# Kept input, sums in 128 columns and a new order on GpSimd in an attention and feed-forward kernel

## Chip, cores and metric

One core of one Trainium2 chip. The metric is device time of one execution in microseconds (us), the median over several runs. The kernel is written by hand for five engines (TensorE, VectorE, ScalarE, GpSimd and SyncE's DMA queue, called SP here), each with its own list of instructions in program order and semaphores between them.

## What is computed

Four sequences (batches) of 256 tokens, 512 wide, attend to 64 context vectors of 128 each, then pass a gated feed-forward block:

```python
x = x + attention(layernorm(x), ctx, ctx, mask)   # 32 heads of 16, 8 key/value heads, softmax over 64
x = x + ffn(layernorm(x))                         # y = (silu(x W1^T) * (x W3^T)) W2^T, 512 -> 1792 -> 512
```

The quantising in the reference divides by a scale and multiplies by it again, so what is left of it are weights times one scale for each 128x128 block. All is in float32.

## The kernel before

Channels lie on partitions, tokens along the free dimension; `xs` holds all four batches' running sum, 4 octets (groups of 128 channels) by 1024 tokens. A layer norm works in turned layout: TensorE turns 128 tokens at a time (a "turn"), VectorE takes their statistics, GpSimd makes the inverse root of the variance (`root_of`, `roots_of`), VectorE normalises, TensorE turns back ("back"), ScalarE copies the result out of PSUM (`first_half` ahead of the attention, `high_half` ahead of the feed-forward block).

Weights come in 14 chunks of 128 hidden channels, each of three pieces of 256 KB, here written (chunk load, kind): kind 0 is w1, 1 is w3, 2 is w2. For each piece SP issues a DMA into one of two raw buffers per kind (a load waits until GpSimd has made the low part of the piece two loads before), ScalarE multiplies by the scales (L890), VectorE or ScalarE makes a rounded high part `w_hi` (L763, L897), GpSimd the remaining low part `w_lo` (L1019; L1035 and L1036 for the nine pieces, "early weights" 0 to 8, that are made ahead of the loop). A product is then three fast matmuls: high by high, high by low, low by high.

The loop has 56 steps: 14 chunks for each of the four batches. A step on TensorE is a half for w1 (12 matmuls), a half for w3 (12), and the output part of two steps earlier (12), with a slot after each of the three, numbered 3n to 3n+2 for step n (42 slots to a batch). In the slots of one batch the attention and both norms of the next one are done, an octet at a time. Which slot does what stands in tables (`SCORE`, `VALUE`, `NORM_AT`, `PIECES`), and every engine's `step` walks the same slots. `NORM_AT` gives each norm's turn and back slots; VectorE normalises a slot ahead of the back slot, ScalarE copies a slot after it, GpSimd makes the roots a slot after the turn. In GpSimd's `step` a third holds, in this order: `low_hidden` (the low part `h_lo` of the hidden activations), `attention` (roots, or the adding of attention to `xs`), `low` (a weight piece).

Ahead of the loop the first batch is done by itself in token halves j = 0, 1: norm, scores (`token_scores`, `half_scores`), exponents on ScalarE (`half_exponent`), then on TensorE `half_sums` (the sums of the exponents, in 512 columns of PSUM, 256 for each pair of octets) and `half_values`. `half_weigh` on VectorE transposes the sums in 32x32 blocks (L694), inverts, transposes back and multiplies. The second norm's turn does not wait for `xs` to hold the sum: `sum_turn_input` multiplies the input by the identity into a PSUM bank (L467) and `sum_turn_attention` adds the attention to it (L474). Statistics, roots (`root_of(2)`, `root_of(3)`), normalisation, back and `high_half` follow, then step 0. GpSimd works through early weights 0 to 6, these two roots, early weights 7 and 8, and the roots of the second batch's first norm in the meantime.

Of the kernel before, what the change touches and what calls it, by code (L numbers as in the profile page):

```python
# [13 lines left out]
P = 128  # L14
# [76 lines left out]
def nt(b, which, j):  # L91
# [15 lines left out]
VALUE = {at + 5: q for q, at in OCTET_AT.items()}  # L107
NORM_AT = {(1, 0): (None, 4), (1, 1): (35, 39), (2, 0): (36, 41), (2, 1): (SLOTS + 30, SLOTS + 35),
           (3, 0): (SLOTS + 32, SLOTS + 38), (3, 1): (2 * SLOTS + 30, 2 * SLOTS + 35)}
# [8 lines left out]
def build(nc, xq, xr, kd, vd, mask, sel, scales, w1, w3, w2, out):  # L118
    with ExitStack() as ctx:
# [3 lines left out]
        def sem(name):  # L123
            return ctx.enter_context(nc.semaphore(name))
# [53 lines left out]
        top_rows = e[:, 2, 2, :]  # L178
        th = sb("th", [P, S])
        tg = sb("tg", [P, S])  # L180
        h = sb("h", [P, 2, S])
# [39 lines left out]
        xn_lo_done = sem("xn_lo_done")  # L221
        xs_read = sem("xs_read")
        tok_done = sem("tok_done")
# [49 lines left out]
        def y_bank(b, o):  # L273

            return s_ps[:, o, 0:S] if b == B - 1 else y_ps[:, o // 2, o % 2 * S:(o % 2 + 1) * S]

        def tokens(b, j):
# [10 lines left out]
        def _(sp):  # L288
# [44 lines left out]
            for k in range(2, len(LOADS)):  # L333
                load_weights(k)
                if k in (5, 9):
                    load_x((k + 3) // 4)
                if k in (6, 10):
                    load_keys((k + 2) // 4, range(0, 2))
                if k in (7, 11):
                    load_keys((k + 1) // 4, range(2, 4))  # L340
                if k in (8, 12):
                    load_values(k // 4)
                if k >= CHUNKS and (k - CHUNKS) % LATER == RAW - 1:
                    store((k - CHUNKS) // LATER)
# [6 lines left out]
        def _(pe):  # L351
# [90 lines left out]
            def half_sums(j, i):  # L442

                pe.wait_ge(e_done, 2 if j == 0 else 3 + i)
                weights = half_exp(j, i)[1]
                sums = half_out(j)[1][:, i * S:(i + 1) * S]
                for r in range(4):
                    last = pe.matmul(sums[32 * r:32 * r + 32, :], ones_p[:, :, :].rearrange("p w d -> p (w d)"), weights[:, r, :],
                                     start=True, stop=True, skip_group_check=True)
                if i == 1:  # L450
                    last.then_inc(sums_done, 1)
# [11 lines left out]

            def sum_turn_input(j):

                for o in range(OCTS):
                    last = pe.matmul(t_bank(0, 1, j, True)[:, o * P:(o + 1) * P], xs[:, o, tokens(0, j)], ident[:, :],  # L467
                                     start=(o == 0), stop=False, skip_group_check=True)
                last.then_inc(xs_read, 1)

            def sum_turn_attention(j):
                pe.wait_ge(a_done, 2 * j + 2)
# [149 lines left out]
            for j in range(2):  # L622
                sum_turn_input(j)
                sum_turn_attention(j)
            for j in range(2):
# [10 lines left out]
        def _(dve):  # L636
# [29 lines left out]
            def normalise(b, which, j):  # L666
                k = nt(b, which, j)
                dve.wait_ge(ln_stat, k + 1)
                dve.wait_ge(ln_rstd, k + 1)
                if k >= 2:  # L670
                    dve.wait_ge(x_back, k - 1)
                dve.tensor_scalar(x_tok[:, k % 2, :], t_bank(b, which, j, True), mv[:, k, 0:1], rstd[:, k:k + 1],
                                  ALU.subtract, ALU.mult).then_inc(ln_norm, 1)
# [14 lines left out]
            def half_weigh(j):  # L688

                values, sums = half_out(j)  # L690
                blocks = xn[:, 2 * j:2 * j + 2, :].rearrange("p o s -> p (o s)").rearrange("p (a c) -> p a c", c=32)
                inverse = x_tok[:, j, :]
                dve.wait_ge(sums_done, j + 1)
                link(dve.transpose(blocks, sums.rearrange("p (a c) -> p a c", c=32)))  # L694
                link(dve.reciprocal(inv[:, :, :], blocks.rearrange("p a (w d) -> p a w d", w=2)[:, :, :, 0]))
                link(dve.transpose(inverse.rearrange("p (a w d) -> p a w d", w=2, d=16),
# [114 lines left out]
            normalise(0, 0, 1)  # L811
            dve.wait_ge(const_pool, 8)
            token_maxima(0)
# [27 lines left out]
        def _(act):  # L841
# [15 lines left out]
            def exponent(q):  # L857
                act.wait_ge(m_done, q - OCTS + 1)
                act.activation(e[:, q % EXPS, :, :], e[:, q % EXPS, :, :], ACT.Exp, scale=SCALE).then_inc(e_done, 1)  # L859

            def half_exponent(j, i):
# [72 lines left out]
            for r in range(2, 4):  # L934
                for w in range(2):
# [5 lines left out]
            act.activation(sel_p[:, :, :, :], sel_raw[:, 0:HALVES, 0:2 * 32].rearrange("p h (w t) -> p w h t", w=2),  # L941
                           ACT.Copy).then_inc(const_act, 1)
            first_half(0, 0)
            first_half(0, 1)
# [9 lines left out]
            half_exponent(1, 1)  # L954
            early(5, 6, 7, 8)
            high_half(0, 0)
# [7 lines left out]
        def _(pool):  # L964
# [43 lines left out]
            def half_add(j):  # L1008
                pool.wait_ge(a_done, 2 * j + 2)
                pool.wait_ge(in_x[j], 16)  # L1010
                pool.wait_ge(x_turned, j + 1)
                pool.wait_ge(xs_read, j + 1)
                stream = xs[:, :, tokens(0, j)]
# [25 lines left out]
            def attention(slot):  # L1039
                if slot in (5, 6):  # L1040
                    half_add(slot - 5)
                if slot - 1 in TURN:
                    roots_of(*TURN[slot - 1])
                if slot - 2 in VALUE:
# [9 lines left out]
            def step(n):  # L1054
                for third in range(3):
                    if third == 1 and n > 0:
                        low_hidden(n - 1)
                    if n < STEPS - CHUNKS:
                        attention(3 * n + third)
                    for k, kind in PIECES.get(3 * n + third - 2, []):  # L1060
                        low(k, kind)

            pool.memset(zeros[:, :], 0.0).then_inc(const_pool, 1)
            pool.memset(nhalf[:, :], -0.5).then_inc(const_pool, 1)
            pool.memset(max2[:, :, :], 0.0).then_inc(const_pool, 1)
            pool.wait_ge(const_pool, 3)
            pool.memset(tops[:, :, :, :, :], 0.0).then_inc(const_pool, 1)
            pool.memset(ones_p[0:64, 0, :], 1.0).then_inc(const_pool, 1)
            pool.memset(ones_p[0:64, 1, :], 0.0).then_inc(const_pool, 1)
            pool.wait_ge(const_pool, 6)  # L1070
            pool.memset(ones_p[64:128, 0, :], 0.0).then_inc(const_pool, 1)
            pool.memset(ones_p[64:128, 1, :], 1.0).then_inc(const_pool, 1)
            pool.wait_ge(const_pool, 8)
            pool.wait_ge(pick_done, 1)
# [9 lines left out]
            pool.tensor_scalar(scl[:, :, 2, :], scl[:, :, 2, :], 0.5, None, ALU.mult).then_inc(scl_done, 1)  # L1084
            for m in range(7):
                early(m)
            root_of(2)
            root_of(3)
            for m in range(7, EARLY):
                early(m)  # L1090
            roots_of(1, 0)
            for n in range(STEPS):
                step(n)
# [57 lines left out]
```

## Time and profile before

| | |
|---|---|
| median of 3 runs | 322.36 us (321.85 to 322.84) |
| profiled execution | 322.62 us, of it 320.5 us from first to last instruction |
| TensorE busy | 307.9 us (96%) |
| VectorE, ScalarE, GpSimd busy | 198.1, 190.8, 183.4 us |
| DMA | 29.1 MB, mean 91 GB/s |

Times in rows are from the start of the span. PE is TensorE's matmul side, PEld its weight loads, DVE VectorE, ACT ScalarE, POOL GpSimd, SP SyncE; an engine with a q is its sequencer. L12 is line 12 of the kernel. A matmul's end is modelled, and a matmul starts before the end of the one ahead of it.

### The profile page before, as it was taken

The page shows a single profiled execution, that of the slowest core. Times are in us where ns is not written, and L with a number is a line of the kernel's source. Part 1 is how long each engine was busy: PE and PEld are TensorE (multiplying, and loading weights), DVE is VectorE, ACT ScalarE, POOL GpSimd, SP SyncE. Part 2 cuts the span into 40 slices and gives each one's busy share as a digit, 9 for nine tenths or more (in the row PEclk, how much of TensorE's full clock was granted, in tenths as well). Part 3 has the DMA queues.
Part 4 walks back from the last instruction along what each step waited for, and adds up shares of the span by engine and source line. Part 5 has one row for each costly group of instructions (what it writes and reads, how often), then busy time and mean ns, then how long its engine had stood idle before and what let it go on. Part 6 is the DMA issues. An engine that isn't in the chain of part 4 may idle for free. (4 is left out here: it accounts for less than half of the span.)

```text
span 320.5 us, 7458 instructions
## 1 busy us (share of the span) xinstructions
PE 307.9 (96%) x2805; PEld 281.4 (88%) x2805; DVE 198.1 (62%) x400; ACT 190.8 (60%) x533; POOL 183.4 (57%) x226
## 2 busy tenths in 40 slices
PE   7899998999999799999999999999999999999996
PEld 3677887879889798997999998998999999999995
DVE  2768859866888666867866556867855332333332
ACT  2585898887876326567664415567665325766630
POOL 3478999685959611455558611364558513566650
PEclk9999999999999999999999999999999999999999
DMA  5827275565434301131131401122132303233001
GB/s 140 275 42 232 66 191 165 139 205 132 135 120 122 98 2 65 35 93 64 44 99 44 122 2 65 35 77 65 60 98 70 95 2 100 66 99 95 5 0 65
DMA packets 30705, 29.12 MB, mean 91 GB/s; under 512 B 13008, under 2 KB 19536, under 8 KB 30672
## 3 DMA queue, kind: packets, MB, share of 16 engines
q1 hardware_dynamic: 29584, 28.54, 31.0%
q8 instruction: 22, 0.36, 0.5%
q10 hardware_dynamic: 1088, 0.13, 0.3%
q14 instruction: 11, 0.09, 0.1%
HBM read 26.56 MB, written 2.10 MB: 89 GB/s over the span
## 5 line engine op out<-in xcount | busy, mean ns | idle before, releaser
L536 PE MATMUL f_ps<-xn_hi,w_hi 128*128 128x256 f32 x448 | 128.2, 287 | 3.3 <-issue 1.7
L537 PE MATMUL f_ps<-xn_hi,w_lo 128*128 128x256 f32 x448 | 124.6, 279 | 0.0
L1019 POOL TENSOR_TENSOR w_lo<-w_raw,w_hi 128x512 fp32r<-128x512 f32 x78 | 100.3, 1293 | 35.1 <-DVE w_hi L763 34.6
L539 PE MATMUL f_ps<-xn_lo,w_hi 128*128 128x256 f32 x432 | 120.4, 279 | 0.0
L890 ACT ACTIVATE w_raw<-w_raw,scl 128x128 f32<-128x128 f32 x344 | 107.2, 390 | 1.0 <-DMA w_raw<-w_dram 1.0
L536 PEld LDWEIGHTS f_ps<-xn_hi,w_hi 128*128 128x128 f32 x448 | 84.1, 188 | 11.1 <-issue 10.2
L537 PEld LDWEIGHTS f_ps<-xn_hi,w_lo 128*128 128x128 f32 x448 | 84.3, 188 | 0.0
L539 PEld LDWEIGHTS f_ps<-xn_lo,w_hi 128*128 128x128 f32 x432 | 81.2, 188 | 0.0
L1051 POOL TENSOR_TENSOR h_lo<-h,h_hi 128x256 fp32r<-128x256 f32 x56 | 41.4, 739 | 66.5 <-ACT h_hi L927 64.4
L740 DVE SCALAR_TENSOR_TENSOR tg<-th,f_ps 128x256 f32<-128x256 f32 x56 | 23.5, 419 | 72.4 <-ACT th L918 72.3
L918 ACT ACTIVATE th<-f_ps 128x256 f32<-128x256 f32 x56 | 21.1, 378 | 50.2 <-PE f_ps L539 45.9
L560 PE MATMUL f_ps<-h_hi,w_hi 128*128 128x256 f32 x168 | 47.8, 284 | 0.0
L561 PE MATMUL f_ps<-h_lo,w_hi 128*128 128x256 f32 x168 | 46.9, 279 | 0.0
L562 PE MATMUL f_ps<-h_hi,w_lo 128*128 128x256 f32 x168 | 46.8, 279 | 0.0
L763 DVE TENSOR_REDUCE w_hi<-w_raw 128x512 fp32r<-128x512 f32 x52 | 35.1, 678 | 4.0 <-ACT w_raw L890 3.9
L927 ACT ACTIVATE h_hi<-h 128x256 fp32r<-128x256 f32 x55 | 22.5, 410 | 21.5 <-DVE h L748 21.5
L560 PEld LDWEIGHTS f_ps<-h_hi,w_hi 128*128 128x128 f32 x168 | 31.6, 188 | 2.9 <-issue 2.9
L561 PEld LDWEIGHTS f_ps<-h_lo,w_hi 128*128 128x128 f32 x168 | 31.6, 188 | 0.0
L562 PEld LDWEIGHTS f_ps<-h_hi,w_lo 128*128 128x128 f32 x168 | 31.6, 188 | 0.0
L748 DVE TENSOR_TENSOR h<-tg,f_ps 128x256 f32<-128x256 f32 x56 | 23.4, 419 | 13.0 <-PE f_ps L539 11.7
L859 ACT ACTIVATE e<-e 128x1024 f32<-128x1024 f32 x12 | 12.7, 1061 | 17.9 <-DVE e L723 17.9
L706 DVE TRANSPOSE_TENSOR_REDUCE max<-s_ps 128x32 f32<-128x1024 f32 x12 | 15.0, 1247 | 5.6 <-PE s_ps L492 5.5
(137 smaller groups left out, 398.2 us busy)
## 6 DMA issues: line engine op xcount, KB each, us to landing
w_raw<-w_dram SPq DMA_DIRECT2D x87, 256.0 KB, 2.7
xs<-xr_dram SPq DMA_DIRECT2D x8, 256.0 KB, 4.2
out_dram<-xs SPq DMA_DIRECT2D x6, 256.0 KB, 2.3
kt<-kd_dram SPq DMA_DIRECT2D x28, 32.0 KB, 2.7
out_dram<-xs SPq DMA_DIRECT2D x4, 128.0 KB, 1.9
vp<-vd_dram SPq DMA_DIRECT2D x16, 16.0 KB, 2.5
e<-sel_dram SPq DMA_DIRECT2D x2, 64.0 KB, 2.7
e<-mask_dram SPq DMA_DIRECT2D x1, 128.0 KB, 3.9
```

The costliest lines, as they stand in the source:

```text
L536: pe.matmul(dst, w_hi[:, ring, kind, o, :], xn_hi[:, b % 2, o, :], start=(o == 0), stop=False)
L537: pe.matmul(dst, w_lo[:, ring, kind, o, :], xn_hi[:, b % 2, o, :], start=False, stop=False)
L539: last = pe.matmul(dst, w_hi[:, ring, kind, o, :], xn_lo[:, b % 2, o, :], start=False, stop=(o == OCTS - 1))
L560: pe.matmul(y, w_hi[:, ring, 2, o, :], hi, start=fresh, stop=False, skip_group_check=True)
L561: pe.matmul(y, w_hi[:, ring, 2, o, :], lo, start=False, stop=False, skip_group_check=True)
L562: return pe.matmul(y, w_lo[:, ring, 2, o, :], hi, start=False, stop=(n % CHUNKS == CHUNKS - 1), skip_group_check=True)
L740: dve.scalar_tensor_tensor(out=tg[:, :], in0=th[:, :], scalar=1.0, in1=g_ps[:, 0:S], op0=ALU.add, op1=ALU.mult).then_inc(tg_done, 1)
L748: dve.tensor_tensor(h[:, n % 2, :], tg[:, :], u_ps[:, 0:S], ALU.mult).then_inc(h_done, 1)
L763: dve.tensor_reduce(w_hi[:, slot, kind, :, :], w_raw[:, kind, k % RAW, :, :].unsqueeze(3), AX.X, ALU.max).then_inc(w_hi_done[kind], 1)
L890: act.activation(raw[:, o, :], raw[:, o, :], ACT.Copy, scale=scl[:, LOADS[k][0], kind, o:o + 1]).then_inc(wd_done[kind], 1)
L1019: pool.tensor_tensor(w_lo[:, slot, kind, :, :], w_raw[:, kind, k % RAW, :, :], w_hi[:, slot, kind, :, :].bitcast(F32), ALU.subtract).then_ ...
L1051: pool.tensor_tensor(h_lo[:, n % H_BUFS, :], h[:, n % 2, :], h_hi[:, n % H_BUFS, :].bitcast(F32), ALU.subtract).then_inc(h_lo_done, 1)
```

## The change

- The first batch's input is kept in turned form: ScalarE copies it from PSUM into the third batch's still unused part of `xs` (`keep`) and later writes it back into the bank where the attention is added (`bring_again`). The eight matmuls of `sum_turn_input` go. VectorE's first normalisation waits for the copy, and SP's load of the third batch's input waits until the kept tokens have been written back.
- `half_sums` writes the sums of all octets into the same 128 columns, each octet on its own partitions (by patterns of ones, `ones_q`, made by three memsets), so the first transpose of `half_weigh` reads 128 columns, not 512.
- GpSimd, ahead of the loop: roots 2 and 3 come before early weight 6, the second batch's roots before early weight 8. In the loop: `attention` (only adds now) before `low_hidden`, and roots after the weight pieces of the third.
- The third batch's first norm goes back in slot 42 (step 14), not 41 (step 13), and all that hangs on the back slot with it.

```diff
-           (2, 0): (36, 41), (2, 1): (SLOTS + 30, SLOTS + 35),
+           (2, 0): (36, SLOTS), (2, 1): (SLOTS + 30, SLOTS + 35),
...
+        ones_q = th[:, 0:OCTS * 40].rearrange("p (o x) -> p o x", x=40)
...
+        def kept(j):
+            return xs[:, :, 2 * S + j * TILE:2 * S + (j + 1) * TILE]
...
                 if k in (5, 9):
+                    if k == 5:
+                        sp.wait_ge(x_again, 2)
                     load_x((k + 3) // 4)
...
             def half_sums(j, i):
                 pe.wait_ge(e_done, 2 if j == 0 else 3 + i)
                 weights = half_exp(j, i)[1]
-                sums = half_out(j)[1][:, i * S:(i + 1) * S]
-                for r in range(4):
-                    last = pe.matmul(sums[32 * r:32 * r + 32, :], ones_p[:, :, :].rearrange("p w d -> p (w d)"), weights[:, r, :],
-                                     start=True, stop=True, skip_group_check=True)
+                sums = half_out(j)[1][:, 0:TILE]
+                patterns = ones_q[:, :, :].rearrange("p o x -> p (o x)")
+                for o in range(2):
+                    for r in range(4):
+                        last = pe.matmul(sums[32 * r:32 * r + 32, :], patterns[:, 32 * (2 * i + o):32 * (2 * i + o + 1)],
+                                         weights[:, r, o * TILE:(o + 1) * TILE], start=(i == 0 and o == 0),
+                                         stop=(i == 1 and o == 1), skip_group_check=True)
...
-            def sum_turn_input(j):
-                for o in range(OCTS):
-                    last = pe.matmul(t_bank(0, 1, j, True)[:, o * P:(o + 1) * P], xs[:, o, tokens(0, j)], ident[:, :],
-                                     start=(o == 0), stop=False, skip_group_check=True)
-                last.then_inc(xs_read, 1)
-            def sum_turn_attention(j):
+            def sum_turn(j):
+                pe.wait_ge(x_again, j + 1)
                 pe.wait_ge(a_done, 2 * j + 2)
...
                 if k >= 2:
                     dve.wait_ge(x_back, k - 1)
+                else:
+                    dve.wait_ge(x_kept, k + 1)
...
-                blocks = xn[:, 2 * j:2 * j + 2, :].rearrange("p o s -> p (o s)").rearrange("p (a c) -> p a c", c=32)
+                blocks = xn[:, 2 * j:2 * j + 2, :].rearrange("p o s -> p (o s)")[:, 0:TILE].rearrange("p (a c) -> p a c", c=32)
...
-                link(dve.transpose(blocks, sums.rearrange("p (a c) -> p a c", c=32)))
+                link(dve.transpose(blocks, sums[:, 0:TILE].rearrange("p (a c) -> p a c", c=32)))
...
+            def keep(j):
+                act.wait_ge(ln_stat, j + 1)
+                act.activation(kept(j), t_bank(0, 0, j).rearrange("p (o t) -> p o t", o=OCTS), ACT.Copy).then_inc(x_kept, 1)
+            def bring_again(j):
+                if j == 0:
+                    act.wait_ge(x_kept, 2)
+                    act.wait_ge(e_done, 4)
+                act.activation(t_bank(0, 1, j, True).rearrange("p (o t) -> p o t", o=OCTS), kept(j), ACT.Copy).then_inc(x_again, 1)
...
+            keep(0)
+            keep(1)
             first_half(0, 0)
...
-            early(5, 6, 7, 8)
+            early(5)
+            bring_again(0)
+            bring_again(1)
+            early(6, 7, 8)
...
             def step(n):
                 for third in range(3):
+                    if n < STEPS - CHUNKS:
+                        attention(3 * n + third)
                     if third == 1 and n > 0:
                         low_hidden(n - 1)
-                    if n < STEPS - CHUNKS:
-                        attention(3 * n + third)
                     for k, kind in PIECES.get(3 * n + third - 2, []):
                         low(k, kind)
+                    if 3 * n + third - 1 in TURN:
+                        roots_of(*TURN[3 * n + third - 1])
...
+            pool.memset(ones_q[:, :, :], 0.0).then_inc(const_pool, 1)
...
+            pool.memset(ones_q[0:64, :, 0:1], 1.0).then_inc(const_pool, 1)
...
+            pool.memset(ones_q[64:128, :, 1:2], 1.0).then_inc(const_pool, 1)
...
-            for m in range(7):
+            for m in range(6):
                 early(m)
             root_of(2)
             root_of(3)
-            for m in range(7, EARLY):
-                early(m)
+            early(6)
+            early(7)
             roots_of(1, 0)
+            early(8)
```

## Rows read from the trace of the kernel before

**Rows 1.** Sums by stretch: PE, PEld, DVE, ACT, POOL busy (count), clock, DMA share, GB/s.

```profile
24.00:34.13 10.13, 9.22 (x99) 7.16 (x91) 9.11 (x21) 5.74 (x18) 8.69 (x13) 1.00 0.57 184
34.13:320.50 286.37, 277.82 (x2417) 260.42 (x2416) 176.09 (x359) 172.10 (x486) 161.58 (x186) 1.00 0.29 82
```

**Rows 2.** Timeline: start, us, engine, line, tiles, count, [idle before, who ended it]; start.

```profile
8.91 0.81 DVE L672 TENSOR_SCALAR x_tok<-f_ps,mv,rstd 128x512 f32<-128x512 f32 x1
...
10.47 0.60 ACT L847 ACTIVATE xn<-f_ps 128x512 f32<-128x512 f32 x1 [3.35 <-PE f_ps L376]
```

**Rows 3.** Timeline, end of the first batch's attention to the first step.

```profile
22.66 0.72 DVE L694 STREAM_TRANSPOSE xn<-s_ps 128x512 f32<-128x512 f32 x1 [2.87 <-PE s_ps L448]
...
23.78 0.98 ACT L890 ACTIVATE w_raw<-w_raw,scl 128x128 f32<-128x128 f32 x3
...
27.92 1.13 PE L474 MATMUL f_ps<-ident,att 128*128 128x128 f32 x8
...
29.09 0.70 DVE L650 BATCH_NORM_STATS2 stat<-f_ps 128x6 f32<-128x512 f32 x1 [0.24 <-PE f_ps L474]
...
34.13 0.19 PEld L536 LDWEIGHTS f_ps<-xn_hi,w_hi 128*128 128x128 f32 x1 [0.32 <-ACT xn_hi L854]
```

**Rows 4.** Groups by line: form, count, busy us, mean ns of one, idle before.

```profile
L729 DVE STREAM_TRANSPOSE sums_t<-s_ps 128x256 f32<-128x256 f32 x12 | 5.3, 445 | 1.4 <-PE s_ps L507 1.3
...
L448 PE MATMUL s_ps<-e,ones_p 128*32 128x256 f32 x32 | 2.1, 382 | 0.0
L460 PE MATMUL s_ps<-e,vp 128*32 128x128 f32 x64 | 2.1, 273 | 0.0
...
L694 DVE STREAM_TRANSPOSE xn<-s_ps 128x512 f32<-128x512 f32 x2 | 1.4, 712 | 2.9 <-PE s_ps L448 2.9
```

**Rows 5.** Timeline of GpSimd, around the first steps.

```profile
31.77 0.61 POOL L1035 CAST w_hi<-w_raw 128x512 fp32r<-128x512 f32 x1
...
35.74 0.24 POOL L991 TENSOR_SCALAR ve<-mv 128x2 f32<-128x2 f32 x1
...
37.90 2.55 POOL L1019 TENSOR_TENSOR w_lo<-w_raw,w_hi 128x512 fp32r<-128x512 f32 x2
...
48.35 2.54 POOL L1019 TENSOR_TENSOR w_lo<-w_raw,w_hi 128x512 fp32r<-128x512 f32 x2 [0.27 <-DVE w_hi L763]
```

**Rows 6.** Weight loads' landing, 48 to 64 us (by tile); then SP's and ScalarE's timeline.

```profile
DMA to landing us min/median/max: 2.6/3.5/4.9
...
52.64 1.93 SPq L311 DMA_DIRECT2D w_raw<-w_dram  x3
...
41.83 2.44 ACT L890 ACTIVATE w_raw<-w_raw,scl 128x128 f32<-128x128 f32 x8
...
55.59 2.44 ACT L890 ACTIVATE w_raw<-w_raw,scl 128x128 f32<-128x128 f32 x8
...
63.04 1.06 ACT L859 ACTIVATE e<-e 128x1024 f32<-128x1024 f32 x1 [0.99 <-DVE e L723]
```

**Rows 7.** Timeline of TensorE, VectorE, ScalarE and GpSimd, steps 11 to 14.

```profile
97.68 1.09 PE L367 MATMUL s_ps<-ident,xs 128*128 128x128 f32 x8 [0.52 <-POOL xs L1006]
...
101.17 0.42 DVE L740 SCALAR_TENSOR_TENSOR tg<-th,f_ps 128x256 f32<-128x256 f32 x1 [0.50 <-ACT th L918]
...
104.05 1.52 DVE L672 TENSOR_SCALAR x_tok<-s_ps,mv,rstd 128x512 f32<-128x512 f32 x2
...
104.43 0.22 POOL L991 TENSOR_SCALAR ve<-mv 128x2 f32<-128x2 f32 x1
...
106.58 2.52 POOL L1019 TENSOR_TENSOR w_lo<-w_raw,w_hi 128x512 fp32r<-128x512 f32 x2
...
107.94 0.35 PE L536 MATMUL f_ps<-xn_hi,w_hi 128*128 128x256 f32 x1 [1.66 <-issue]
...
110.82 1.03 PE L376 MATMUL s_ps<-ident,x_tok 128*128 128x128 f32 x8
...
111.45 1.09 ACT L847 ACTIVATE xn<-s_ps 128x512 f32<-128x512 f32 x2 [4.50 <-PE s_ps L376]
```

More of the change, by code:

```diff
@@ L107 @@
 VALUE = {at + 5: q for q, at in OCTET_AT.items()}
-NORM_AT = {(1, 0): (None, 4), (1, 1): (35, 39), (2, 0): (36, 41), (2, 1): (SLOTS + 30, SLOTS + 35),
+NORM_AT = {(1, 0): (None, 4), (1, 1): (35, 39), (2, 0): (36, SLOTS), (2, 1): (SLOTS + 30, SLOTS + 35),
            (3, 0): (SLOTS + 32, SLOTS + 38), (3, 1): (2 * SLOTS + 30, 2 * SLOTS + 35)}
@@ L221, in build @@
         xn_lo_done = sem("xn_lo_done")
-        xs_read = sem("xs_read")
+        x_kept = sem("x_kept")
+        x_again = sem("x_again")
         tok_done = sem("tok_done")
@@ L622, in _ @@
             for j in range(2):
-                sum_turn_input(j)
-                sum_turn_attention(j)
+                sum_turn(j)
             for j in range(2):
@@ L690, in half_weigh @@
                 values, sums = half_out(j)
-                blocks = xn[:, 2 * j:2 * j + 2, :].rearrange("p o s -> p (o s)").rearrange("p (a c) -> p a c", c=32)
+                blocks = xn[:, 2 * j:2 * j + 2, :].rearrange("p o s -> p (o s)")[:, 0:TILE].rearrange("p (a c) -> p a c", c=32)
                 inverse = x_tok[:, j, :]
                 dve.wait_ge(sums_done, j + 1)
-                link(dve.transpose(blocks, sums.rearrange("p (a c) -> p a c", c=32)))
-                link(dve.reciprocal(inv[:, :, :], blocks.rearrange("p a (w d) -> p a w d", w=2)[:, :, :, 0]))
+                link(dve.transpose(blocks, sums[:, 0:TILE].rearrange("p (a c) -> p a c", c=32)))
+                link(dve.reciprocal(inv[:, :, :].rearrange("p (o a) w -> p o a w", o=OCTS),
+                                    blocks.rearrange("p a (o z) -> p o a z", z=8)[:, :, :, 0:2]))
                 link(dve.transpose(inverse.rearrange("p (a w d) -> p a w d", w=2, d=16),
@@ L811, in _ @@
             normalise(0, 0, 1)
-            dve.wait_ge(const_pool, 8)
+            dve.wait_ge(const_pool, 11)
             token_maxima(0)
@@ L1011, in half_add @@
                 pool.wait_ge(x_turned, j + 1)
-                pool.wait_ge(xs_read, j + 1)
                 stream = xs[:, :, tokens(0, j)]
@@ L1041, in attention @@
                     half_add(slot - 5)
-                if slot - 1 in TURN:
-                    roots_of(*TURN[slot - 1])
                 if slot - 2 in VALUE:
@@ L1067, in _ @@
             pool.memset(tops[:, :, :, :, :], 0.0).then_inc(const_pool, 1)
+            pool.memset(ones_q[:, :, :], 0.0).then_inc(const_pool, 1)
+            pool.wait_ge(const_pool, 5)
             pool.memset(ones_p[0:64, 0, :], 1.0).then_inc(const_pool, 1)
             pool.memset(ones_p[0:64, 1, :], 0.0).then_inc(const_pool, 1)
-            pool.wait_ge(const_pool, 6)
+            pool.memset(ones_q[0:64, :, 0:1], 1.0).then_inc(const_pool, 1)
+            pool.wait_ge(const_pool, 8)
             pool.memset(ones_p[64:128, 0, :], 0.0).then_inc(const_pool, 1)
             pool.memset(ones_p[64:128, 1, :], 1.0).then_inc(const_pool, 1)
-            pool.wait_ge(const_pool, 8)
+            pool.memset(ones_q[64:128, :, 1:2], 1.0).then_inc(const_pool, 1)
+            pool.wait_ge(const_pool, 11)
             pool.wait_ge(pick_done, 1)
```

## The prediction

> **What bounds the kernel now.** I read the sums by stretch first. From 34.1 us on TensorE is busy 277.8 of 286.4 us: the steps are a queue of matmuls, and only what makes TensorE wait there, or what delays its first step, can move the end. Before that, TensorE is not the bound: from 24.0 to 34.1 VectorE is busy 9.1 of 10.1 us and the work is one chain through several engines [rows 1]. The change touches three places: the start (0 to 12 us), the end of the first batch's attention (21 to 34 us), and steps 12 to 14 (96 to 115 us). For each I read the timeline and asked who ended the last wait. I write (k,kind) for a weight piece, kind 0, 1, 2 standing for w1, w3, w2.
>
> **Start: kept input.** Two ScalarE copies (128x512, PSUM to SBUF) are added, and VectorE's two normalisations now wait for them. The same form costs 0.60 us (L847), and ScalarE sits idle 3.35 us up to 10.47, that is from 7.1 [rows 2]. The first copy can run at 7.1 to 7.7 and the normalisation begins at 8.91, so it has 1.2 us in hand; the second has about as much. Three memsets more on GpSimd, each like the tiny ones ahead of it, lie in an idle stretch there. Cost: 0, and 1 us for each us that a copy ends after 8.9.
>
> **End of the first batch's attention.** The chain is: sums done, VectorE transpose at 22.66, two such weighings back to back, attention turned by TensorE at 27.92, statistics at 29.09 (waiting for just that), root, normalisation, turn back, ScalarE copy, first step at 34.13 [rows 3].
> - The sums in 128 columns: 64 matmuls of 128 columns (L460) and 32 of 256 columns (L448) both take 2.1 us, so splitting each in two costs TensorE nothing. VectorE's transpose falls from 128x512 to 128x128. The rows have 712 ns at 512 columns and 445 ns at 256; the straight line through them gives 0.31 us at 128, so 0.40 us each, 0.80 for the two [rows 4]. The bounds are 0.53 (no cheaper than 256 columns) and 1.07 (in proportion to columns, 0.18 us). I take the line, since it runs through both rows.
> - The eight input matmuls ahead of the attention's leave TensorE; ScalarE writes the kept tokens into the bank instead. ScalarE is free for that at 23.78 + 0.98 = 24.76 [rows 3]. At 0.60 us each the copies end at 25.4 and 26.0. The second turn needs its one at 27.92 - 0.80 = 27.1. The write to PSUM has no row of this size; at twice 0.60 it would end at 27.2 and cost 0.1 us. I take 0.
> - The two early roots no longer stand behind GpSimd's seventh early weight. Without that move the root would wait for it; with it, the 0.80 us go through to the first step: 33.3 instead of 34.1.
>
> **The price of that: GpSimd is later in the first steps.** Early weight 6 now comes after the roots. GpSimd needs (35.74 - 31.77)/2 = 2.0 us for one. Roots and weights until the first weight of the loop (L1019, 37.90) are the same set plus one: it starts at 37.90 - 0.80 + 1.9 to 2.0, about 39.0, so 1.1 us later, while TensorE is 0.8 us earlier. The idle 0.27 us ahead of 48.35 absorbs a little, which leaves 0.8 us [rows 5]. No step of TensorE starts with a piece that is as fresh as that. But each of these pieces frees a buffer, SP's queue issues the next weight DMA only then, and ScalarE's dequantising stands in order behind its landing. So SP's queue is what I checked, at 2.6 to 4.9 us from issue to landing, median 3.5 [rows 6]:
> - (4,2) is issued when early weight 8 is done, at 39.0, into an empty queue: with 2.6 us it lands at 41.6. ScalarE wants it in the middle of the 41.83 group, 43.05 - 0.80 = 42.25. Margin 0.6.
> - (7,0) is issued at 52.64, behind key loads. Now 0.8 later and landing after 3.5: 56.9. ScalarE wants it at 55.59 + 1.22 - 0.80 = 56.0. It is 0.9 us late. ScalarE then has 0.99 us idle ahead of the exponent at 63.04, which waits for VectorE: that covers it, barely [rows 6].
> - Later pieces gain margin as GpSimd catches up.
> I take a cost of 0; if the cover fails, the 0.80 us are given back step for step, up to all of them.
>
> **Steps 12 to 14.** TensorE's longest wait after its first step is at 107.94, 1.66 us marked "issue". It is the second half of step 13, which needs the low part of (13,1). GpSimd made the roots (2,0) from 104.43, 2.15 us, and only then two weights at 106.58, 1.26 each; the first ends at 107.84, and TensorE starts 0.10 later [rows 7]. In the change GpSimd takes weight (13,1) ahead of these roots. What stands before the two is the same work in another order (weight (13,0) and roots (1,1) change places), so (13,1) starts at 104.43 at the latest and is done at 105.7. TensorE's idle begins at 107.94 - 1.66 = 106.28. The wait goes: 1.66 by its row, 1.83 from start to start, since a matmul starts before the modelled end of the one ahead. I take 1.75.
> - What is late next? Roots (2,0) end at 107.85 instead of 106.58. VectorE normalises the third batch's tokens a slot later, behind h of step 13, at about 108.1 (TensorE's half ends at 106.2 + 1.4, h takes some 0.4), so 0.2 us in hand; the pair takes 1.52 and is done at 109.6. TensorE turns them back after that half, an output part and the first half of step 14, 1.4 us each (107.94 to 110.82 is two such pieces), 106.2 + 3 x 1.4 = 110.4: 0.8 in hand. The first ScalarE copy began 0.63 us after that turn and the pair took 1.09 [rows 7], so they end at 112.1; the scores that need them begin a turn (some 0.9 us) and a half step (1.4) after 110.4, at 112.7: 0.6 in hand. Cost 0, each us beyond these margins 1 us.
> - Attention ahead of h_lo on GpSimd lets the last add of batch 1 run 0.7 us sooner, so the turn at 97.68 no longer waits its 0.52 us. I count nothing for it: the turn back behind it needs the two normalisations of 104.05 to 105.57. They have no idle ahead of them; they stand in VectorE's queue since 101.17, which begins with a wait for ScalarE's tanh, not for that turn [rows 7]. TensorE would come 0.5 us sooner and wait there.
> - Roots at slots 73, 75 and 115 give way to a weight too; their normalisation comes three or four slots later, so 1.3 us there are covered: 0. An h_lo behind an add comes 0.7 us later and is used a step later: 0.
> - SP's new wait ahead of the third batch's input is for the copies of 26.0; SP reaches it behind the loads of chunk 5, whose buffers come free after 39.0: 0, for it and for the loads behind it.
>
> **Sum.** 0.80 + 1.75 = 2.55 us. The profiled execution took 322.62 us (span 320.5 and 2.1 around it): 320.07. It lies 0.26 over the median of the runs shown, 322.36, so 319.8.
>
> **Rivals.**
> - A, the forecast: both gains arrive, 319.8 (319.4 to 320.2 by the bounds of the transpose and the wait).
> - B, GpSimd's lateness eats the first gain: one of the loads above lands 0.6 us later than reckoned, ScalarE hands it on. Against it stand the margins, for it that they are thin and that (7,0) is late already. Only the 1.75 remain: 320.6.
> - C, the third batch's tokens become the new wait: the copies end after the scores want them. It needs 0.6 us more than reckoned, and from there takes us for us; with 1.7 us of it 0.8 remain: 321.5.
> - D, the turn at 97.68 also pays, because VectorE's queue moves up with it: 0.5 more, 319.3.
> - E, slower: TensorE's clock. The granted clock is 1.00 of full speed, the 2.4 GHz level, in all stretches [rows 1]. The input matmuls fill TensorE now; without them it idles, by the times above, some 0.4 and 0.7 us before the two turns. If the clock fell to 1.2 GHz there and stayed through the first steps, each us of that loses half a us: slower than before from 5.1 us at the low level on, 322.8 with six. Against it: the 1.66 us of idle ahead of 107.94 stand there now with the clock at 1.00 [rows 1, 7]. The Trainium skill, "TensorE: Matmul & The Clock Gate", section "What's actually happening", says that the gate sets the clock by how busy TensorE has lately been and that idleness brings the lower level; by that rule less filling speaks against the change, and the sum would be E's. The trace has a longer gap with no fall, so it gets little.
> - F, the transposes get no cheaper and the rest holds: 320.6 or, with the loads late as in B, 321.4.
>
> **How the numbers follow.** A 0.53, B 0.20, C 0.08, D 0.07, E 0.05, F 0.07. The likeliest is 319.8. The range 319.1 to 321.0 takes in A, B, D and half of F with 0.3 for the runs' spread, and leaves out C and E. This measurement can tell about 0.3% (1 us) from no change: faster by more than that means under 321.4, which is A, B, D and most of F, 0.83; within 0.3%: C and some of F, 0.12; slower 0.05.
>
> **What would show it.** The transposes at about 0.31 us; the first step's matmul at 33.3; TensorE with no wait over 0.3 us before the second half of step 13; the two normalisations still ahead of the turn back. Wrong would be: ScalarE waiting for a weight DMA between 42 and 65 us with TensorE waiting after it (B); a wait at the first scores of the third batch (C); a granted clock below 1.00 (E).

## The result, and the profile after

The changed kernel takes 319.5 us, the median of four runs (319.33 to 319.7), beside 322.37 us for the kernel before (321.85 to 322.84); the ratio is 0.9912, with a 95% interval of 0.9894 to 0.9929. The prediction was 319.8 (319.1 to 321.0). The profiled execution took 319.47 us with a span of 317.37 us, 3.17 less than the 320.54 of before.

The sums by stretch answer to [rows 1]; the columns are the same:

```profile
24.00:33.47 9.47, 7.75 (x91) 5.54 (x83) 8.39 (x21) 6.84 (x20) 6.87 (x11) 1.00 0.54 168
33.47:317.40 283.93, 277.13 (x2417) 259.84 (x2416) 176.16 (x359) 172.31 (x486) 163.37 (x188) 1.00 0.30 84
```

Up to the first step TensorE is busy 7.75 us, 1.47 less than before, and its granted clock is still 1.00. From the first step on it is busy 277.1 us, 0.7 less than before, in a stretch that is 2.4 us shorter.

The timeline, in the order of [rows 2], [rows 3], [rows 5], [rows 6] and [rows 7] (start, duration, engine, line, operation, tiles, count, idle time before and what ended it):

```profile
7.02 0.58 ACT L875 ACTIVATE xs<-f_ps 128x512 f32<-128x512 f32 x1
...
8.05 0.60 ACT L875 ACTIVATE xs<-f_ps 128x512 f32<-128x512 f32 x1 [0.46 <-DVE ve L663]
...
8.76 0.81 DVE L682 TENSOR_SCALAR x_tok<-f_ps,mv,rstd 128x512 f32<-128x512 f32 x1
...
22.73 0.32 DVE L704 STREAM_TRANSPOSE xn<-s_ps 128x128 f32<-128x128 f32 x1 [2.88 <-PE s_ps L461]
...
24.72 1.11 ACT L881 ACTIVATE f_ps<-xs 128x512 f32<-128x512 f32 x2
...
26.41 0.69 DVE L710 TENSOR_TENSOR att<-s_ps,x_tok 128x512 f32<-128x512 f32 x1
...
27.25 1.13 PE L483 MATMUL f_ps<-ident,att 128*128 128x128 f32 x8 [0.73 <-DVE att L710]
...
28.19 0.57 POOL L1005 TENSOR_TENSOR root<-ve,nhalf 128x1 f32<-128x1 f32 x1 [1.33 <-DVE ve L663]
...
33.47 0.39 PE L545 MATMUL f_ps<-xn_hi,w_hi 128*128 128x256 f32 x1
...
39.19 2.54 POOL L1045 TENSOR_TENSOR w_lo<-w_raw,w_hi 128x512 fp32r<-128x512 f32 x2
...
56.74 1.28 ACT L912 ACTIVATE w_raw<-w_raw,scl 128x128 f32<-128x128 f32 x4 [0.52 <-DMA w_raw<-w_dram]
...
62.37 1.06 ACT L870 ACTIVATE e<-e 128x1024 f32<-128x1024 f32 x1 [0.76 <-DVE e L734]
...
96.31 1.03 PE L377 MATMUL s_ps<-ident,xs 128*128 128x128 f32 x8
...
103.09 1.28 POOL L1045 TENSOR_TENSOR w_lo<-w_raw,w_hi 128x512 fp32r<-128x512 f32 x1
...
104.22 1.38 PE L386 MATMUL s_ps<-ident,x_tok 128*128 128x128 f32 x8 [0.38 <-DVE x_tok L682]
...
105.35 0.36 PE L545 MATMUL f_ps<-xn_hi,w_hi 128*128 128x256 f32 x1
...
107.38 1.53 DVE L682 TENSOR_SCALAR x_tok<-s_ps,mv,rstd 128x512 f32<-128x512 f32 x2
...
109.64 1.03 PE L386 MATMUL s_ps<-ident,x_tok 128*128 128x128 f32 x8
...
111.93 0.63 PE L497 MATMUL s_ps<-mask_split,sel_p 128*128 128x256 f32 x4
...
243.20 1.03 PE L386 MATMUL s_ps<-ident,x_tok 128*128 128x128 f32 x8
```

The reader is to see four things. The first step starts at 33.47, before at 34.13 [rows 3]. The turn at 96.31 has no wait, where before it waited 0.52 us; instead the turn back at 104.22 waits 0.38 us for VectorE. The second half of step 13 starts at 105.35 with no wait, before at 107.94 after 1.66 us [rows 7]. And the last turn back, after which nothing but steps is left, is at 243.20; in the kernel before that row is

```profile
245.75 1.04 PE L376 MATMUL s_ps<-ident,x_tok 128*128 128x128 f32 x8
```

so 2.55 us are gained up to there. The 2.55 are 0.66 ahead of the first step and 1.89 between. The rest of the 3.17 us, 0.6, comes after it: the last 74.8 us have become 74.2.

The groups by line of the changed kernel (form, count, busy us, mean ns of one, idle before) answer to [rows 4]:

```profile
L461 PE MATMUL s_ps<-e,th 128*32 128x128 f32 x64 | 2.1, 274 | 0.0
...
L875 ACT ACTIVATE xs<-f_ps 128x512 f32<-128x512 f32 x2 | 1.2, 588 | 0.5 <-DVE ve L663 0.5
L881 ACT ACTIVATE f_ps<-xs 128x512 f32<-128x512 f32 x2 | 1.1, 587 | 0.0
L704 DVE STREAM_TRANSPOSE xn<-s_ps 128x128 f32<-128x128 f32 x2 | 0.6, 312 | 2.9 <-PE s_ps L461 2.9
```

The sums take 2.1 us as before in 64 matmuls of 128 columns, and the first transpose takes 312 ns.

### The profile page after: what moved, and what is told of

It reads as the page before. It is cut to its first block and busy times, and to the rows that moved or that the text cites. A ratio compares the mean times of both kernels' runs of the same rounds, so it can differ in the third digit from the quotient of the medians.

```text
span 317.4 us, 7500 instructions
## 1 busy us (share of the span) xinstructions
PE 306.2 (96%) x2821; PEld 279.9 (88%) x2821; DVE 197.4 (62%) x400; ACT 193.3 (61%) x537; POOL 183.6 (58%) x229
```

## The experiments

All kernels below compute everything. Executions of one kernel differ by some tenths of a microsecond, single ones by more, in part because the chain ahead of the first step begins at another moment in each (22.14 to 22.82 us among these traces). So the table has, beside the ratio to the kernel before, three lengths from rows of each profiled run. *Chain* is from VectorE's first transpose of the sums to the first matmul of step 0; *steps* from there to the last turn back; *rest* from there to the end of the span. Traces that share a part agree closely on its length: the chain is 11.45 to 11.47 us in the four kernels with the start of before, and the steps are 211.62 us in the three with the loop of before.

| kernel | median us | ratio (95% interval) | chain | steps | rest |
|---|---|---|---|---|---|
| before | 322.37 | | 11.47 | 211.62 | 74.8 |
| after | 319.50 | 0.9912 (0.9894 to 0.9929) | 10.74 | 209.73 | 74.2 |
| s3_slot_alone | 322.54 | 1.0001 (0.9986 to 1.0017) | 11.47 | 211.62 | 74.8 |
| s2_order_alone | 320.69 | 0.9944 (0.9923 to 0.9965) | 11.45 | 210.02 | 74.2 |
| s1_steps_alone | 320.46 | 0.9934 (0.9917 to 0.9951) | 11.46 | 209.72 | 74.2 |
| p1_start_alone | 321.79 | 0.9968 (0.9957 to 0.9980) | 10.74 | 211.62 | 74.8 |
| p2_sums_512 | 320.12 | 0.9920 (0.9902 to 0.9937) | 11.52 | 209.77 | 74.2 |
| p3_input_matmuls | 320.10 | 0.9925 (0.9904 to 0.9946) | 11.40 | 209.82 | 74.2 |
| p4_early_order | 319.59 | 0.9918 (0.9893 to 0.9943) | 11.76 | 209.70 | 74.2 |
| u1_adds_after | 318.95 | 0.9889 (0.9874 to 0.9904) | 10.74 | 209.86 | 74.2 |
| u2_roots_first | 320.72 | 0.9941 (0.9928 to 0.9955) | 10.73 | 211.28 | 74.2 |
| b1_late_round | 318.85 | 0.9887 (0.9865 to 0.9909) | 10.73 | 209.18 | 74.2 |
| b2_late_rounds | 319.74 | 0.9925 (0.9898 to 0.9952) | 10.73 | 209.79 | 74.2 |
| b3_late_rounds_new_early | 319.66 | 0.9908 (0.9893 to 0.9922) | 10.72 | 210.59 | 74.2 |

The kernel before was run again beside each set; its medians there were 322.62 (s and p1), 322.62 (p2 to p4, b1) and 322.69 (u, b2, b3).

### Each part by itself

**s1_steps_alone** is the kernel before with GpSimd's new order in the loop and the third batch's new slot; **s2_order_alone** has the order alone, **s3_slot_alone** the slot alone. **p1_start_alone** is the changed kernel with the loop order and the slot of before, so only what lies ahead of the loop is new.

```diff
 s3 (and, with it, s1):
-           (2, 0): (36, 41), (2, 1): (SLOTS + 30, SLOTS + 35),
+           (2, 0): (36, SLOTS), (2, 1): (SLOTS + 30, SLOTS + 35),
 s2 (and, with it, s1), GpSimd's step:
+                    if n < STEPS - CHUNKS:
+                        attention(3 * n + third)
                     if third == 1 and n > 0:
                         low_hidden(n - 1)
-                    if n < STEPS - CHUNKS:
-                        attention(3 * n + third)
...
+                    if 3 * n + third - 1 in TURN:
+                        roots_of(*TURN[3 * n + third - 1])
...
-                if slot - 1 in TURN:
-                    roots_of(*TURN[slot - 1])
```

> The kernel before with GpSimd's new order in the loop and the third batch's slot 42, the start as before. Theory (two separate gains that add): the first step's matmul stays at 34.1 us, the second half of step 13 starts at about 106.0 instead of 107.9, span about 318.6, time about 320.5. Rival (the later part only pays together with the earlier start): the wait ahead of that half stays over 1 us, time over 321.3.

> The kernel before with GpSimd's new order in the loop alone, the third batch going back in slot 41 as before. Theory (the order makes the gain, the slot only keeps it): the 1.66 us wait goes, but the roots of the third batch now end later, VectorE's normalisation for slot 41 waits for them and the low halves of the second batch queue behind it; TensorE waits about 0.5 us at the turn back of slot 41: time about 321.0. Rival (the order alone does it all): as with the slot, 320.5. Second rival (the wait is only handed on): 322.2 or more.

> The kernel before with slot 42 for the third batch alone. Theory: GpSimd still makes the roots ahead of weight (13,1), so the second half of step 13 still starts at 107.9 and nothing is gained: 322.4, within 0.3. Rival (the slot carries the gain): 1 us or more faster.

> The changed kernel with GpSimd's loop order and the slot of before: the start alone. Theory: first step's matmul at 33.5, step 13 waits as before, all of it 0.65 us earlier; ScalarE waits about 0.5 us for weight (7,0) and nobody else does: time 321.7. Rival (the later GpSimd gives the gain back in the first steps): step 6 starts at 63.5 as before, time 322.4.

The two halves are independent: p1 has the chain of the changed kernel (10.74) and the steps of before, s1 the other way round, and their gains in the rows, 0.73 and 1.90 us, are those of the changed kernel. The order carries the steps' gain; the slot gives nothing by itself, and 0.3 us on top of the order. The timelines show why. Without the slot, in s2:

```profile
107.33 0.81 DVE L672 TENSOR_SCALAR x_tok<-s_ps,mv,rstd 128x512 f32<-128x512 f32 x1 [1.51 <-POOL rstd L996]
108.65 0.80 DVE L672 TENSOR_SCALAR x_tok<-s_ps,mv,rstd 128x512 f32<-128x512 f32 x1
108.85 1.32 PE L376 MATMUL s_ps<-ident,x_tok 128*128 128x128 f32 x8
```

VectorE waits for the roots, which now come after a weight, and the turn back in slot 41 then stretches to 1.32 us, since it waits for the second normalisation. In s1, a slot later, it takes 1.03 us. That is the 0.3 (about 0.5 was expected).

### The halves of the start

**p2_sums_512** keeps the copies but writes the sums in 512 columns again. **p3_input_matmuls** keeps the sums in 128 columns but turns the input by eight matmuls again, with no copies. **p4_early_order** has GpSimd's order ahead of the loop as before.

```diff
 p2:
-                sums = half_out(j)[1][:, 0:TILE]
+                sums = half_out(j)[1][:, i * S:(i + 1) * S]
...
 p3:
-                sum_turn(j)
+                sum_turn_input(j)
+                sum_turn_attention(j)
...
 p4:
-            for m in range(6):
+            for m in range(7):
                 early(m)
             root_of(2)
             root_of(3)
-            early(6)
-            early(7)
-            roots_of(1, 0)
-            early(8)
+            for m in range(7, EARLY):
+                early(m)
+            roots_of(1, 0)
```

> The changed kernel with the sums in 512 columns again (matmuls and first transpose of before), the kept input as changed. Theory (both halves of the start's change are needed, since each leaves one engine late): VectorE is 0.40 us later at each of the two transposes, the second turn waits for it, the first step's matmul comes at 34.1 to 34.2 instead of 33.47, time about 320.2. Rival (leaving out the input matmuls is enough): 33.5 and 319.5.

> The changed kernel with the input matmuls of before instead of the kept input (no ScalarE copies), the sums in 128 columns as changed. Theory (both are needed): the second half's input matmuls end at about 27.9 on TensorE, though the attention is there at 27.1, so the first step's matmul comes at 34.1 and the time is about 320.1. Rival (the shorter transposes are enough): 33.5 and 319.5.

> The changed kernel with GpSimd's early weights and roots in the order of before (weight 6 ahead of the two roots). What the prediction said (the root would wait for weight 6 and take the gain): first step 0.6 us or more later, time 320.2. What the trace of after suggests against it: weight 6 would end at about 29.0, root 2 at 29.6, and VectorE asks for it at 29.45: first step only 0.15 later at about 33.6, ScalarE no longer waits 0.5 us for weight (7,0), time about 319.6.

Each of the first two takes the gain of the chain away, all but 0.07 us at most (11.52 and 11.40, against 11.47 before). This is read from the rows: their medians lie 0.6 us over the changed kernel's, but the intervals overlap. In p3 VectorE is earlier, but TensorE has four blocks of eight matmuls to do one behind the other, with no wait between them:

```profile
25.30 1.16 PE L477 MATMUL f_ps<-ident,xs 128*128 128x128 f32 x8
...
26.30 1.06 PE L484 MATMUL f_ps<-ident,att 128*128 128x128 f32 x8
...
27.19 1.06 PE L477 MATMUL f_ps<-ident,xs 128*128 128x128 f32 x8
...
28.09 1.06 PE L484 MATMUL f_ps<-ident,att 128*128 128x128 f32 x8
```

The last of them starts at 28.09, in the changed kernel at 27.25. So shorter transposes and fewer matmuls are worth next to nothing one without the other.

p4 is less plain. Its time can't be told from the changed kernel's, yet its profiled run has lost 1.02 us in the chain. Its timeline:

```profile
26.45 1.28 ACT L912 ACTIVATE w_raw<-w_raw,scl 128x128 f32<-128x128 f32 x4 [0.99 <-DMA w_raw<-w_dram]
...
27.79 0.61 POOL L1061 CAST w_hi<-w_raw 128x512 fp32r<-128x512 f32 x1 [1.30 <-ACT w_raw L912]
...
29.71 0.57 POOL L1005 TENSOR_TENSOR root<-ve,nhalf 128x1 f32<-128x1 f32 x1
...
30.39 0.27 DVE L670 TENSOR_SCALAR newton<-root,ve 128x1 f32<-128x1 f32 x1 [1.24 <-POOL root L1005]
```

The load of early weight 6 landed late (26.42 us), GpSimd waited for it 1.30 us with the first root behind it, and the root came at 29.71 instead of 28.19; VectorE waited 1.24 us for it. b2_late_rounds, below, has the same order of early weights; there the load landed at 25.38 and its timeline is

```profile
27.00 0.61 POOL L1064 CAST w_hi<-w_raw 128x512 fp32r<-128x512 f32 x1 [0.23 <-ACT w_raw L915]
...
28.92 0.57 POOL L1008 TENSOR_TENSOR root<-ve,nhalf 128x1 f32<-128x1 f32 x1
29.50 0.55 POOL L1010 TENSOR_TENSOR root<-ve,nhalf 128x1 f32<-128x1 f32 x1
...
29.60 0.27 DVE L670 TENSOR_SCALAR newton<-root,ve 128x1 f32<-128x1 f32 x1 [0.18 <-POOL root L1008]
```

The first root is 0.7 us later than in the changed kernel, but VectorE reads it only behind the statistics of the second half (at 29.45 in the changed kernel) and so waits no more than 0.18 us. The second root comes when its own input is ready, and the chain is 10.73: nothing is lost. In b1_late_round, which has the new order, the same load landed later still (27.07), and the chain is 10.73 too. So the new order of the early weights gives the chain nothing when the load is in time; it takes the chain out of reach of a late one. Of p4's ten runs seven lie between 319.17 and 319.80, which points to the load being mostly in time, but only one of them has a trace. Two executions with the old order stand out, 323.19 us here and 322.38 us in b2: their mean granted clock is 0.995, where every other execution of the kernels in the table has 0.998 or more. No trace of these two was kept, so what happened in them stays open.

### The halves of the loop order

**u1_adds_after** is the changed kernel with `low_hidden` ahead of `attention` again; **u2_roots_first** has the roots ahead of the third's weights again.

```diff
 u1:
-                    if n < STEPS - CHUNKS:
-                        attention(3 * n + third)
                     if third == 1 and n > 0:
                         low_hidden(n - 1)
+                    if n < STEPS - CHUNKS:
+                        attention(3 * n + third)
 u2:
+                    if 3 * n + third - 1 in TURN:
+                        roots_of(*TURN[3 * n + third - 1])
                     for k, kind in PIECES.get(3 * n + third - 2, []):
                         low(k, kind)
-                    if 3 * n + third - 1 in TURN:
-                        roots_of(*TURN[3 * n + third - 1])
```

> The changed kernel with one thing of GpSimd's loop order undone: in each third the low part of h comes again ahead of the adding of the attention. Theory (the turn at slot 36 was a wait off the path): that turn waits again, some 0.68 us from start to start, and the turn back in slot 39 waits 0.54 us less, since the two normalisations set its time anyway; the step that follows is at most 0.15 us later and the total is 0 to 0.15 us over the changed kernel's, about 319.6. Rival (the earlier add pays in full): 0.68 us lost, 320.2. The matmul pitch after the last turn back tells whether this half of the order is what goes with the 116.7 ns: if so it is 117.8 here and 0.6 us more are lost.

> The changed kernel with the other half of GpSimd's loop order undone: the roots come again ahead of the third's weight pieces, the adds stay ahead of the low part of h. Theory (the low part of (13,1) standing behind the roots of the third batch is the whole of the wait in step 13): the second half of step 13 starts some 1.9 us later than in the changed kernel, against 2.58 - 0.67 = 1.91 us that its steps gained on the kernel before there; 321.4. Rival (the earlier add alone moves GpSimd's queue up, so that the weight is no longer late): under 0.7 us lost, 320.2 or less. If the matmul pitch of the last batch hangs on the roots, 0.6 us are lost on top: 322.0.

u1, timeline of TensorE:

```profile
96.96 1.09 PE L377 MATMUL s_ps<-ident,xs 128*128 128x128 f32 x8 [0.55 <-POOL xs L1033]
...
104.38 1.21 PE L386 MATMUL s_ps<-ident,x_tok 128*128 128x128 f32 x8
...
105.34 0.36 PE L545 MATMUL f_ps<-xn_hi,w_hi 128*128 128x256 f32 x1
```

The wait ahead of the turn is back, the one ahead of the turn back is gone, and the half step after both is at 105.34, in the changed kernel at 105.35, though u1's first step began 0.12 sooner (33.35). The adds' earlier place is worth 0.13 us of steps (209.86 against 209.73), as the theory had it. Its median lies 0.55 us under the changed kernel's with the same span; that much two sets of runs differ.

u2, timeline of GpSimd and TensorE:

```profile
102.91 0.23 POOL L1018 TENSOR_SCALAR ve<-mv 128x2 f32<-128x2 f32 x1
...
105.06 2.52 POOL L1045 TENSOR_TENSOR w_lo<-w_raw,w_hi 128x512 fp32r<-128x512 f32 x2
...
106.43 0.36 PE L545 MATMUL f_ps<-xn_hi,w_hi 128*128 128x256 f32 x1 [1.14 <-issue]
```

The weight stands behind the roots again, ends at 105.06 + 2.52/2 = 106.32, and TensorE starts 0.11 later. From the first step to here are 73.37 us, in the changed kernel 71.88: 1.49 us lost, between the theory's 1.91 and the rival's 0.7. The earlier add has moved GpSimd's queue up by the rest: the roots start 69.85 us after the first step, before 70.30 (104.43 - 34.13, [rows 3, 7]).

### Two waits that are left

**b1_late_round** is the changed kernel with VectorE's rounding of weight (13,2) moved behind h of step 12 and the two normalisations for which the turn back at 104.22 waits. **b2_late_rounds** and **b3_late_rounds_new_early** move the rounding of (4,2) in the same way as well, since TensorE's longest wait (0.83 us in the changed kernel, at 48.11) ends with an h behind that rounding; b2 has GpSimd's early order of before, b3 the new one.

```diff
 VectorE's step, b1 with (12,), b2 and b3 with (2, 12):
-                    for k, kind in PIECES.get(3 * n + third - 1, []):
-                        if kind not in ROUNDED_BY_ACT:
-                            round_weights(k, kind)
+                    at = 3 * n + third - 1
+                    late = [3 * m for m in (12,)]
+                    for slot in ([] if at in late else [at - 1, at] if at - 1 in late else [at]):
+                        for k, kind in PIECES.get(slot, []):
+                            if kind not in ROUNDED_BY_ACT:
+                                round_weights(k, kind)
```

> The changed kernel with one VectorE instruction moved: the rounding of weight (13,2), 0.67 us, comes after h and the two normalisations of step 12 and no longer ahead of them. Theory (after the change the turn back of slot 39 waits for VectorE's queue, 0.5 us, and that queue is not moved by the earlier turn): the wait at the turn back goes, the second half of step 13 starts about 0.5 us sooner at 104.8, the low part of (13,1) is there at 104.4, time about 319.0. Rival (another engine ends that wait too, the roots at 102.4 or ScalarE): 319.5.

> The changed kernel, GpSimd's early order as before, and VectorE rounds two weight pieces a third later: (13,2), so that h of step 12 and the two normalisations come first (0.5 us gained when done alone), and (4,2), so that h of step 2 comes first. Theory: TensorE's wait of 0.99 us at 47.0, which ends with that h, falls by the 0.68 us of the round; with the 0.5 us the total is about 318.3, 0.5 under the version that moves (13,2) alone. Rival: the low part of (4,2) then comes later on GpSimd, its buffer comes free later and a load of the next chunks lands late: part or all of the 0.68 us is given back, 318.5 to 319.0. Where the seventh early weight's load lands after 26 us, the root behind it on GpSimd waits and 0.65 us are lost on top.

> As the version with two late rounds, but with the changed kernel's early order on GpSimd (roots ahead of early weight 6), in which GpSimd reaches its first weight of the loop 1.3 us later. Theory (late loads are covered by ScalarE's idle time ahead of the exponent at 62.4 us, 0.76 us of it left): the round of (4,2) moves GpSimd by about 1 us more there, the cover is used up, and the gain of 0.68 us at step 2 comes back as a wait of TensorE behind ScalarE between 56 and 66 us: 318.5 to 319.0. Rival (the loads have more room than their landing shows): no such wait and 318.2, the same as or under the version with the early order of before.

b1, timeline:

```profile
102.23 1.52 DVE L682 TENSOR_SCALAR x_tok<-s_ps,mv,rstd 128x512 f32<-128x512 f32 x2
...
103.15 1.31 PE L386 MATMUL s_ps<-ident,x_tok 128*128 128x128 f32 x8
103.67 0.68 DVE L774 TENSOR_REDUCE w_hi<-w_raw 128x512 fp32r<-128x512 f32 x1
```

The turn back no longer waits, and the steps are 0.55 us shorter than in the changed kernel. Among these kernels it has the shortest steps and the lowest median, 318.85. It beats the kernel before by 0.9 to 1.4%; that it beats the changed kernel is shown by its rows, not by its times, whose intervals overlap.

b2 and b3 gain what was expected at 48 us and give it back. b3, timeline:

```profile
47.56 0.36 PE L545 MATMUL f_ps<-xn_hi,w_hi 128*128 128x256 f32 x1 [0.24 <-DVE h L759]
...
50.50 2.52 POOL L1048 TENSOR_TENSOR w_lo<-w_raw,w_hi 128x512 fp32r<-128x512 f32 x2 [1.10 <-DVE w_hi L774]
...
59.14 1.28 ACT L915 ACTIVATE w_raw<-w_raw,scl 128x128 f32<-128x128 f32 x4 [3.25 <-DMA w_raw<-w_dram]
...
63.43 0.35 PE L545 MATMUL f_ps<-xn_hi,w_hi 128*128 128x256 f32 x1 [1.16 <-DVE tg L751]
...
70.62 0.39 PE L497 MATMUL s_ps<-mask_split,sel_p 128*128 128x256 f32 x1 [1.19 <-DVE att L747]
```

The wait at 48 us falls from 0.83 to 0.24. But the late rounding makes GpSimd wait, the buffer comes free later, and the load of (7,0) is issued at 54.77 instead of 53.63. It also takes longer to land, 4.34 us instead of 3.08, so it is there at 59.12 instead of 56.72. ScalarE stands idle 3.25 us, and TensorE waits behind it at two places: 1.16 us where the changed kernel has 0.22, and 1.19 where it has 0.30. This is rival B's mechanism, met from the other side, with the load's own time as about half of the lateness: steps of 210.59 where b1 has 209.18.

In b2, with the early order of before, GpSimd is earlier but then waits for the same rounding:

```profile
50.37 2.53 POOL L1048 TENSOR_TENSOR w_lo<-w_raw,w_hi 128x512 fp32r<-128x512 f32 x2 [3.02 <-DVE w_hi L774]
```

The load of (7,0) is issued at 54.64, counted from the first step as late as in b3 (21.28 and 21.24 us after it), and lands after 3.32 us, at 57.96. ScalarE waits 2.33 us; TensorE waits 0.38 us at the first place and 1.20 at the second. So most of what b2 has over b3 in its steps comes from how long one load took, not from the early order, and why it took longer in b3 was not looked into. Both medians, 319.74 and 319.66, lie over what was expected.

## Why the prediction was right, and where it was not

- **Start, kept copies: right.** They end at 7.60 and 8.65, the two normalisations start at 8.76 and 10.03 (8.91 and 9.97 before), so 1.16 and 1.38 us were in hand where 1.2 was reckoned.
- **Transposes: right.** 312 ns against 0.31 us: the straight line through 445 and 712 ns goes on to 128 columns. The multiplication that ends the second weighing (26.41) starts 3.68 us after the first transpose, before 4.48: the full 0.80.
- **"The 0.80 us go through to the first step": a size off.** The chain gained 0.73. The second turn starts 0.84 us after that multiplication does, before 0.78, so 0.06 are given back there. TensorE has been idle 0.73 us by then, where before it had no wait; that this is the reason was not tested. Against the span it was 0.66, as the chain began 0.07 later.
- **ScalarE's writing back: right.** 0.59 us each, both done at 25.83; p3 shows that the eight matmuls had to leave.
- **The early roots: the step that failed.** The prediction said of GpSimd's new early order: "Without that move the root would wait for it; with it, the 0.80 us go through". b2 has the old order and the whole gain: its first root comes at 28.92 instead of 28.19, but VectorE asks for it only at about 29.4, behind the statistics of the second half, and waits 0.18 us. So the prediction had the root on the chain, and it was off it by more than half a microsecond. p4's profiled run has the old order and none of the gain, because the load of early weight 6 landed late there.
- **GpSimd later in the first steps: right in kind.** 1.29 us at its first weight of the loop (39.19 against 37.90) where 1.1 was reckoned. (7,0) landed at 56.72, reckoned 56.9; ScalarE waited 0.52 us and had 0.76 of its 0.99 left ahead of the exponent. That the cover was thin is seen in b3, where a load that lands 2.40 us later uses it up.
- **Steps 12 to 14: right, and 0.14 too small.** From the first step to the second half of step 13 are 73.81 us before (107.94 - 34.13), 71.99 in u1 (105.34 - 33.35), where the turn still waits, and 71.88 in the changed kernel. So the wait was worth 1.82, close to the upper end of its bounds (1.83), where 1.75 was taken, and the adds' earlier place 0.11 more. The roots, normalisations, turn back and scores of the third batch came with no wait (107.38, 109.64, 111.93). u2 shows that the roots' place is what matters.
- **The turn at 97.68 counted at nothing: right but for those 0.11.** TensorE came sooner and waited ahead of the turn back, as u1 shows. b1 shows what was left there, 0.55 us.
- **Rival E: did not come.** With TensorE idle 0.73 us ahead of the turn the granted clock stayed at 1.00, the 2.4 GHz level, in both stretches, and it is 0.999 or 1.00 in all four executions. The Trainium skill, "TensorE: Matmul & The Clock Gate", section "What's actually happening", says that idleness brings the lower level; this gap, and the 1.66 us in the kernel before, brought no fall. Whether something of the kind lies behind the two executions at 0.995 of p4 and b2 is not known.
- **A term was missing.** The sum was 2.55 us, and the rows up to the last turn back give 2.55, by two errors that cancel (0.66 for 0.80, 1.89 for 1.75), which is luck. The span fell by 3.17: the last 0.6 us are in no step of the prediction. The medians fell by 2.87, since the profiled run of before lay 0.25 over its median.

## What to carry to other kernels

On an engine that works in order, put first what the busiest engine waits for next, and then follow every item that became later through its buffer, its load and the engine behind the load; a margin of half a microsecond carried this change, and a load that landed 2.4 us later did not fit into it. Before a value is made earlier, look when its reader asks for it: the early roots were made earlier for a reader that came later. Of two waits in a row on one engine, the first is worth only what the second leaves of it. An edit that shows no gain in one trace may guard against a load that is late only in some executions: look at the landing times of several.

## What was not expected of the hardware

In the last 74 us, where only steps are left and the granted clock is 1.00, matmuls have two paces. The groups by line for 255 to 300 us, first of the kernel before, then of the changed one:

```profile
L536 PE MATMUL f_ps<-xn_hi,w_hi 128*128 128x256 f32 x88 | 24.6, 281 | 0.0
```

```profile
L545 PE MATMUL f_ps<-xn_hi,w_hi 128*128 128x256 f32 x85 | 23.7, 279 | 0.0
```

From start to start a matmul takes 117.8 ns in the one and 116.7 ns in the other, a mean over some 170 matmuls between 255 and 275 us; over the rest of the kernel that is the 0.6 us. The three kernels with the whole of GpSimd's loop order of before (before, s3, p1) have the slow pace there in their profiled runs, the eleven others the fast one, u1 and u2 among them, each of which has one half of that order; s2's program for TensorE is that of the kernel before, instruction for instruction. In the last stretch it begins at the last turn back. But a pace does not belong to a kernel: in the kernel before, 41 matmuls between 200 and 205 us run at 116.7 ns, and in s1, which ends at the fast pace, the mean between 225 and 230 us is 117.9. What sets it, and whether it is the same in executions without a trace, stays open; no run was made for it alone.
